# Attention steps moved inside the last MLP group, and the first rows scaled from a contiguous copy

## The edit

1. Prologue. ScalarE copies the strided phases of the samples to a contiguous buffer `xd` while VectorE computes the variances. The reciprocal and the root are done in two halves, the root writes `rd` in the phases' order, and VectorE multiplies `xd` by `rd` (`scale_apart`) in place of two strided operands.
2. In each group the fourth broadcast of the roots (`RB`) is issued ahead of the row stores of place 2.
3. MLP. The split of the features for the group after next (`split_f`) follows the last first-layer chunk instead of ending the group, and in groups 4, 8 and 12 the first weighted sum waits until the second is due.
4. Group 15. Its four chunks use banks 7 and 2, so banks 0 and 1 are free. The tail's first scores, their maxima and Exp (`probs`), the transposes of the probabilities and their copies are issued between these chunks, through `PRIMED`; other tail steps are issued earlier too. The sigmoid of the second half of the clips, and the two VectorE pieces around it, come later in the tail's first round.
5. Buffers. `HF` is split in two, and `mx` and `prob_sums` lie elsewhere, so that nothing in use is overwritten.

```diff
--- before.py
+++ after.py
...
@@ -525,9 +530,9 @@
             if has(g, "batch"):
                 roots_stored(g)
             rows(1)
-            wides(0, 3)
+            wides(0, 4)
             rows(2)
-            wides(3, 5)
+            wides(4, 5)
             rows(3)
             wides(5, 7)
             rows(4)
@@ -627,12 +632,29 @@
             nc.scalar.activation(row_slot(m)[:, 0, :], ps[:, m % 3, :], ACT.Copy).then_inc(high_ready, 1)
 
         def roots(group):
-            act.wait_ge(inv_ready, group + 1)
+            act.wait_ge(inv_ready, group)
             nc.scalar.activation(rstd0[:, :], var0[:, :], ACT.Sqrt).then_inc(rstd_ready, 1)
 
+        def taken_apart(k):
+            nc.scalar.activation(xd[:, k].rearrange("p (r q) -> p r q", r=4), phases(k), ACT.Copy).then_inc(s.apart, 1)
+
+        def root_half(h):
+            act.wait_ge(s.inv_half, h + 1)
+            q = slice(h * CH // 8, (h + 1) * CH // 8)
+            ins = nc.scalar.activation(rd[:, :].rearrange("p (r q) -> p r q", r=4)[:, :, q],
+                                       var0[:, :].rearrange("p (q r) -> p r q", r=4)[:, :, q], ACT.Sqrt)
+            if h:
+                ins.then_inc(rstd_ready, 1)
+
+        act.wait_ge(x_in, 16)
         for j in range(NSTEP):
             turned_out(j)
-        roots(0)
+            if j:
+                taken_apart(j - 1)
+        for k in range(NSTEP - 1, K0):
+            taken_apart(k)
+        for h in range(2):
+            root_half(h)
         for m in range(NTAP):
             high(m)
 
@@ -818,10 +840,28 @@
             at = row_slot(m)
             nc.vector.tensor_tensor(at[:, 1, :], ps[:, m % 3, :], at[:, 0, :].bitcast(F32), ALU.subtract).then_inc(low_ready, 1)
 
-        pull(inverse(0), 2)
+        def inverse_half(h):
+            cols_of = slice(h * CH // 2, (h + 1) * CH // 2)
+            nc.vector.reciprocal(var0[:, cols_of], rstd0[:, cols_of]).then_inc(s.inv_half, 1)
+
+        def scale_apart(m):
+            if m == 0:
+                dve.wait_ge(rstd_ready, 1)
+            if m >= 3:
+                dve.wait_ge(low_ready, m - 2)
+            if m < K0:
+                dve.wait_ge(s.apart, m + 1)
+                nc.vector.tensor_tensor(ps[:, m % 3, :], xd[:, m], rd[:, :], ALU.mult).then_inc(scaled, 1)
+            else:
+                nc.vector.tensor_copy(ps[:, m % 3, :], rd[:, :]).then_inc(scaled, 1)
+
+        dve.wait_ge(var_ready, NSTEP)
+        chain(nc.vector.tensor_scalar(rstd0[:, :], var0[:, :], 1.0 / (P - 1), EPS, ALU.mult, ALU.add))
+        for h in range(2):
+            inverse_half(h)
         for m in range(NTAP + 1):
             if m < NTAP:
-                scale(m)
+                scale_apart(m)
             if m:
                 low(m - 1)
 
@@ -1196,12 +1236,16 @@
 
 def z_bank(n):
 
-    return (0, 1, 7)[n % 3]
+    return (0, 1, 7)[n % 3] if n < mlp_before(NG - 1) else (7, 2)[n % 2]
 
 
 def bank_free(n):
 
-    return max(n - 2, 0)
+    last = mlp_before(NG - 1)
+    if n < last:
+        return max(n - 2, 0)
+    before = [m for m in range(n) if z_bank(m) == z_bank(n)]
+    return before[-1] + 1 if before else last
 
 
 MLP_CHUNKS = mlp_before(NG - 1) + KC
@@ -1280,10 +1324,11 @@
     nc.gpsimd.tensor_tensor(sb["WM"][:, q % SLOTS], E3[:, :, 0, :], E3[:, :, 1, :], ALU.subtract).then_inc(wm_ready, 1)
 
 
-PRIMED = {"tensor": {(12, 1): 2, (12, 4): 2, (13, 0): 2, (13, 1): 2, (13, 4): 2, (13, 7): 2, (14, 3): 2, (14, 6): 2},
-          "vector": {(12, 2): 2, (12, 5): 2, (12, 7): 2, (13, 1): 2, (13, 3): 2, (13, 5): 2, (13, 6): 2, (13, 7): 2,
-                     (14, 7): 2},
-          "scalar": {(13, 2): 2, (14, 0): 2, (14, 4): 2}}
+PRIMED = {"tensor": {(11, 1): 2, (11, 5): 2, (12, 3): 2, (12, 4): 2, (13, 0): 2, (13, 4): 2, (14, 1): 2, (14, 5): 2,
+                     (15, 0): 4, (15, 1): 2, (15, 2): 2, (15, 3): 2},
+          "vector": {(11, 3): 2, (11, 7): 2, (12, 1): 2, (12, 4): 2, (12, 7): 2, (13, 1): 2, (13, 3): 2, (13, 4): 2,
+                     (14, 7): 2, (15, 1): 2, (15, 2): 4},
+          "scalar": {(12, 5): 2, (13, 5): 2, (14, 3): 2, (15, 1): 2, (15, 2): 2, (15, 3): 2}}
 
 
 def importance_mlp(nc, a, sb, s, bank):
@@ -1445,13 +1490,17 @@
             for j, (layer, k) in enumerate(mlp_order(i)):
                 if layer == 1:
                     split_z(mlp_before(i) + j, i + 1, k)
+                elif (i and i % SUMS == 0) and k == 0:
+                    pass
                 else:
+                    if (i and i % SUMS == 0) and k == 1:
+                        weigh(i, 0)
                     weigh(i, k)
                 if (i, j) == (9, 1):
                     importance_add(nc, dve, half, sb, s)
                 if (i, j) == (9, 6):
                     importance_cumulate(nc, dve, half, sb)
-                if j + 1 == len(mlp_order(i)) and i + 2 < NG:
+                if (layer, k) == (1, KC - 1) and i + 2 < NG:
                     split_f(i + 2)
                 pull(tail_steps, PRIMED["vector"].get((i, j), 0))
                 yield
@@ -1509,7 +1558,7 @@
                             importance_turn(nc, pe, half, sb, first_banks(bank))
                         pull(tail_steps, PRIMED["tensor"].get((i, j), 0))
                     yield
-        pull(tail_steps, 2 * W)
+        pull(tail_steps, 2)
         logits(NG // SUMS - 1)
 
     return Engines(sync, gpsimd, scalar, vector, tensor)
...
@@ -1678,14 +1727,14 @@
             for q in groups(k, "first"):
                 first(q)
                 yield
+            for q in groups(k, "experts"):
+                hidden0(q)
+                yield
+            for q in groups(k, "second"):
+                probs_t(q)
+                yield
             if k == 0:
                 importance_sigmoid(nc, act, half, sb)
-            for q in groups(k, "experts"):
-                hidden0(q)
-                yield
-            for q in groups(k, "second"):
-                probs_t(q)
-                yield
             for q in groups(k, "experts"):
                 hidden(0, q)
                 yield
@@ -1792,8 +1841,6 @@
             for q in groups(k, "front"):
                 features(q)
                 yield
-            if k == 0:
-                importance_add(nc, dve, half, sb, s)
             for q in groups(k, "first"):
                 moments_first(q)
                 less_mean(0, H0, q)
@@ -1805,7 +1852,7 @@
                 layer_norm(0, q)
                 yield
             if k == 0:
-                importance_cumulate(nc, dve, half, sb)
+                importance_add(nc, dve, half, sb, s)
             for q in groups(k, "second"):
                 residual(q)
                 yield
@@ -1813,6 +1860,8 @@
                 moments_second(q)
                 less_mean(1, H1, q)
                 yield
+            if k == 0:
+                importance_cumulate(nc, dve, half, sb)
             for q in groups(k, "front"):
                 norm_pooled(q)
                 yield
@@ -1878,7 +1927,7 @@
         def scores(turn, q):
             one = (turn + q) % 2
             if turn == 0:
-                pe.wait_ge(s.z_gelu, MLP_CHUNKS)
+                pe.wait_ge(s.z_gelu, mlp_before(NG - 1))
                 pe.wait_ge(qk_ready, 2 * q + 2)
                 until(pe, h1_ready, q - W + 1)
             else:
...
```

More of the change, by code:

```diff
@@ L150 @@
         ("prod", [P, 2, STEP_T * K0], F32), ("red", [P, 2, STEP_T], F32), ("var0", [P, CH], F32), ("rstd0", [P, CH], F32))
+FRONT = (("xd", [P, K0, CH], F32), ("rd", [P, CH], F32))
 SET_ROWS = (("S", [P, SR, 2, CH], F32R), ("ps", [P, 3, CH], F32))
@@ L157 @@
 FIRST_FREE = NSETS * SET * 3 // 4 // GS - LOOP_FROM
-TAIL_LATE_FIRST = (("HF", [P, SLOTS, 3, GS, P], F32), ("PR", [P, SLOTS, GS, P], F32), ("H1", [P, SLOTS, GS, D], F32),
-                   ("mx", [P, SLOTS, 2, GS], F32), ("prob_sums", [P, SLOTS, GS], F32))
+TAIL_LATE_FIRST = (("HF0", [P, SLOTS // 2, 3, GS, P], F32), ("gap5", [P, DM], F32), ("PR", [P, SLOTS, GS, P], F32),
+                   ("HF1", [P, SLOTS // 2, 3, GS, P], F32), ("H1", [P, SLOTS, GS, D], F32))
 TAIL_EARLY_FIRST = (("XT", [P, SLOTS, 2, 2, P], F32), ("QK", [P, SLOTS, 2, 2, P], F32), ("Vt", [P, SLOTS, GS, D + 1], F32))
@@ L170 @@
                      ("cs", [B, T3 + 1], F32), ("isum", [B, 2], F32), ("iota", [P, D + 1], F32), ("route", [1, B], I32),
-                     ("b3", [B, 1], F32), ("power", [P, GS], F32))
+                     ("b3", [B, 1], F32), ("power", [P, GS], F32), ("mx", [P, SLOTS, 2, GS], F32), ("prob_sums", [P, SLOTS, GS], F32))
 def row_bytes(table):
@@ L187, in skip @@
     def skip(at, name, size):
-        at.enter_context(nc.sbuf_tensor(name, [P, size // 4], F32))
+        if size:
+            at.enter_context(nc.sbuf_tensor(name, [P, size // 4], F32))
     with ExitStack() as at:
-        skip(at, "gap3", FIRST_FREE * GS * T3 * 4)
+        lay(at, FRONT)
+        skip(at, "gap3", FIRST_FREE * GS * T3 * 4 - row_bytes(FRONT))
         lay(at, SETS)
@@ L308, in __init__ @@
```

(18 more changed lines are left out.)

## The computation

```python
h = relu(cnorm(conv(x, w0, b0, stride=5)))         # 2048 steps; then conv1, 2, 3: 512, 256, 128 steps
f = transpose(h)                                   # 64 clips, 128 steps, 128 channels
z = gelu(f @ mlp_w1 + b1)                          # 128 -> 512
z = gelu(z @ mlp_w2 + b2)                          # 512 -> 512
imp = sigmoid(z @ mlp_w3 + b3) + 1e-5              # one weight for each time step
imp = imp / sum(imp) * 64
cs = cumsum(imp)                                   # pooling weights wmat come from cs
h = relu(cnorm(einsum('btn,btc->bnc', wmat, f)))
h = h + attention(layernorm(h))                    # softmax(Q K / sqrt(d)) V, one head for each clip
h = h + experts(layernorm(h), route_id)            # in, two routed layers with a shared part, out
```

## Baseline

| what | value |
|---|---|
| measured, median of 3 runs | 1086.37 us (1084.98 to 1088.91) |
| the profiled execution's own time | 1088.19 us |
| its span in the profile | 1086.4 us |
| TensorE (PE) busy over the span | 1014.5 us (93%) |
| VectorE (DVE) / ScalarE (ACT) / GpSimd (POOL) busy | 776.9 / 608.8 / 330.5 us |
| prologue up to the first matmul of the first convolution | 0 to 42.25 us, PE busy 17.61 us of 43.00 |
| DMA queues, stretch 30 to 33 us | busy share 0.86, 288 GB/s |
| MLP behind the convolutions, 700 to 928.3 us | PE busy 217.4 of 228.3 us |
| first round of the tail, 928.3 to 951.6 us | PE busy 17.86, DVE 19.17, ACT 11.21 of 23.30 us |

### One profiled run, no edit

The page is one execution under the profiler, slowest core; times in us unless marked ns, Lnnn a source line. Parts: engine busy times, 40 slices in busy tenths (PEclk is TensorE's granted clock), DMA queues, the critical chain, the costliest instruction groups (busy, mean ns, idle before and its releaser), DMA issues.

```text
span 1086.4 us, 15985 instructions
## 1 busy us (share of the span) xinstructions
PE 1014.5 (93%) x5004; PEld 793.4 (73%) x5004; DVE 776.9 (72%) x1717; ACT 608.8 (56%) x1147; POOL 330.5 (30%) x753
## 2 busy tenths in 40 slices
PE   6499999999999999999999998889999999799998
PEld 5378777777767877776777785666877677578887
DVE  6857777687786777777666778765556676799982
ACT  2345667566576566666656666643344333476765
POOL 1112344223343222333322230104002413387831
PEclk9699999999999999999999999999999999899998
DMA  2612245313425322435332321120000000122322
GB/s 68 171 31 70 74 124 152 80 41 99 111 87 151 98 51 70 128 111 144 95 84 53 87 79 50 50 94 18 1 1 1 1 2 1 55 60 70 85 74 55
DMA packets 62417, 77.98 MB, mean 72 GB/s; under 512 B 16201, under 2 KB 44716, under 8 KB 59836
## 3 DMA queue, kind: packets, MB, share of 16 engines
q1 hardware_dynamic: 57084, 60.10, 19.3%
q0 software_dynamic: 4960, 16.77, 6.2%
q10 hardware_dynamic: 288, 0.08, 0.0%
HBM read 54.51 MB, written 13.93 MB: 63 GB/s over the span
## 4 chain that ended last, share of the span: by engine, by line
PE 57%; DVE 20%; issue 7%; DMA 7%; ACT 6%; POOL 2%; SPq 1%; DVEq 0%; ACTq 0%; POOLq 0%
PE bank L1055 22%; PE bank L1472 15%; PE bank L1080 5%; DMA RB<-roots 5%; PE bank L1037 3%; DVE N L862 3%; DVE A L881 2%; PE bank L1105 2%; PE bank L1924 2%; DVE A L852 2%; DVE iv L960 2%; DVE ps L801 1%; PE bank L1016 1%; DVE st L1708 1%; DVE A L883 1%
## 5 line engine op out<-in xcount | busy, mean ns | idle before, releaser
L1055 PE MATMUL bank<-A,wc 128*128 128x512 f32 x1536 | 406.9, 399 | 1.9 <-DVE A L852 1.9
L1055 PEld LDWEIGHTS bank<-A,wc 128*128 128x128 f32 x1536 | 286.1, 189 | 79.1 <-issue 15.1
L852 DVE SCALAR_TENSOR_TENSOR A<-bank,A 128x512 fp32r<-128x512 f32 x256 | 170.9, 683 | 117.1 <-ACT A L643 115.2
L643 ACT ACTIVATE A<-bank 128x512 fp32r<-128x512 f32 x256 | 148.7, 598 | 92.5 <-PE bank L1037 89.5
L1472 PE MATMUL bank<-A,R 128*128 128x512 f32 x768 | 184.9, 395 | 5.8 <-ACT Y L1375 4.1
L1472 PEld LDWEIGHTS bank<-A,R 128*128 128x128 f32 x768 | 144.3, 189 | 44.3 <-ACT Y L1375 6.2
L1080 PE MATMUL bank<-A,wc 128*128 128x512 f32 x576 | 153.8, 402 | 14.9 <-DVE A L883 14.9
L1080 PEld LDWEIGHTS bank<-A,wc 128*128 128x128 f32 x576 | 106.0, 188 | 49.2 <-DVE A L883 25.7
L1037 PE MATMUL bank<-R,W 128*128 128x512 f32 x256 | 101.1, 399 | 20.8 <-DMA R<-scratch 20.8
L654 ACT ACTIVATE Y<-bank,bc 128x512 f32<-128x512 f32 x112 | 76.9, 686 | 71.9 <-PE bank L1055 49.5
L1375 ACT ACTIVATE Y<-bank,cols 128x512 f32<-128x512 f32 x64 | 43.9, 688 | 121.0 <-PE bank L1472 121.0
(11 more groups left out here) (162 smaller groups left out, 1323.0 us busy)
## 6 DMA issues: line engine op xcount, KB each, us to landing
RB<-roots SPq DMA_DIRECT2D x112, 256.0 KB, 4.1
scratch<-S SPq DMA_DIRECT2D x44, 256.0 KB, 2.5
R<-scratch POOLq DMA_DIRECT2D x62, 176.0 KB, 3.4
GW<-wx SPq DMA_DIRECT2D x64, 129.0 KB, 2.2
R<-scratch POOLq DMA_DIRECT2D x62, 88.0 KB, 3.7
xs<-in_xpad SPq DMA_DIRECT2D x4, 642.5 KB, 6.6
wx<-in_wr SPq DMA_DIRECT2D x1, 2064.0 KB
out<-O SPq DMA_DIRECT2D x16, 128.0 KB, 2.0
```

Of the source, the lines that this page charges most:

```text
L643: nc.scalar.activation(A0[:, slot, 0, r, 1:T1 + 1], P0[r][:, :], ACT.Relu).then_inc(h0_high, 1)
L852: nc.vector.scalar_tensor_tensor(A0[:, slot, 1, r, 1:T1 + 1], P0[r][:, :], 0.0, A0[:, slot, 0, r, 1:T1 + 1].bitcast(F32), ALU.max, ALU.sub ...
L1055: mm = nc.tensor.matmul(conv_bank(g, s)[:, :], wc1[:, w, tap, :], A0[:, s % 2, x, r, o:o + T1], start=(n == 0), stop=(n == 23))
```

## Timing with the edit

The kernel needs nearly the same time, 0.49% more.

The changed kernel takes 1092.85 us, median of 20 runs (1088.75 to 1099.15); the kernel before takes 1088.06 us over 20 runs (1084.98 to 1090.41). The ratio is 1.0049, 95% interval 1.0037 to 1.0062: slower by about half a per cent, where 0.6% faster was forecast. (The forecast set out from 1086.37 us, the median of three runs; over 20 runs the same kernel takes 1.7 us more.) The profiled execution's own time is 1092.42 us, its span 1090.6 us; its mean granted clock is 0.972 of full speed against 0.978 in the profile before.

A forecast was written before the change was run, and what follows sets the result against it. TensorE was taken to pace most of the span, so only its gaps could give time. Terms of 2.0 + 2.5 + 1.0 + 0.5 = 6.0 us off 1086.37 us gave 1080.4 us, range 1074.5 to 1085.0.

The forecast's parts named there:

- the wide rows sent earlier give perhaps 0.5 us: Broadcasts of the roots in each group: issuing them earlier was counted as a gain of perhaps 0.5 us.
- outside the prologue, the MLP and the tail's first round TensorE has no gaps: Whole kernel: TensorE paces most of the span, so only gaps in those three places can give time; no size given.
- 5.5 us counted for the prologue, the MLP and the round behind it: Three terms of the sum: prologue 2.0 us, MLP 2.5 us, group 15 with the tail's first round 1.0 us.
- The prologue: counted 2.0 us: Prologue: contiguous multiplies save 0.26 us per tap, 2.6 us for ten; of 2.8 us, 2.0 us counted, as stores may trail.
- the 2.8 that the prediction began with: Prologue: full gain before any discount, 2.6 us from ten contiguous multiplies and some 0.2 us from halving the root.
- Halving the root, counted at 0.2 us: Prologue: doing the root in halves adds some 0.2 us of gain.
- as the prediction feared: End of the prologue: stores already hold the DMA queues at 0.86 of their time, so they may now trail.
- The MLP: counted 2.5 us: MLP: earlier split features shorten TensorE's waits of 2.3 and 1.8 us; 2.5 of the 4.1 us counted.
- The end of the MLP and the first round of the tail: counted a gain of 1.0 us: Group 15 and tail's first round: scores and Exp move inside the group; VectorE's remaining work ends only about 1 us earlier.
- the last weighted sum would stand on VectorE behind features and moments: Group 15: the last sum queues on VectorE behind features and moments, so the logits come about 5 us later.
- The price of the extra table loads on ScalarE: Group 15: Exp between two Gelus costs two table loads, 2.6 us, one load being 1.28 us.
- the strongest way to the slower side: Group 15 and behind: Exp and loads hold the last Gelus, losing 8 us or more against 5 gained: about 1090 us.

## Review

### Why the prediction was wrong

**The main cause.** The kernel became slower because one broadcast was moved ahead of three row stores. The moved broadcast must wait for a free buffer, and with it now wait the stores behind it, which used to go out early: in group 6 at 291.38 us, 1.6 us ahead of VectorE's first multiply into `N`; now at 296.59, 1.1 us behind the start of that multiply. There they stand directly ahead of the fifth broadcast. So in groups 2, 6 and 10 TensorE, which had waited 0.85, 1.23 and 1.43 us, waited 2.04, 2.24 and 2.09 us. Behind two of these waits its clock fell from 2.4 to 1.2 GHz for 3.4 us (ten matmuls in the time of sixteen). With that reorder alone, the kernel before took 1091.46 us (ratio 1.0034, 1.0017 to 1.0050); with all of the change but the reorder it took 1088.78 us (1.0000, 0.9983 to 1.0018); all of it together was measured at 1.0049 (1.0037 to 1.0062). That the reorder made the kernel slower is shown; that the rest gave nothing is the second half of the miss, and it stands further below.

**The step that failed: "the wide rows sent earlier give perhaps 0.5 us".** The wide rows are the broadcasts. The prediction saw that the fourth broadcast came earlier and priced that alone. It did not ask what then stood ahead of the next one. The fourth indeed came sooner, VectorE waiting 0.26 us for it in group 6 where it had waited 1.50; the fifth made it wait 2.07 us, nearer to TensorE's need. The sum had no term for the stores at all, and where 0.5 us of gain was counted the reorder alone lost 3.5 us by the medians (1.8 to 5.4 by the interval). It also rested on the view that outside the prologue, the MLP and the tail's first round TensorE has no gaps; in the convolutions it was idle 13.5 of 603.1 us. With all five broadcasts ahead of the stores the waits fell to about 1 us and the kernel took 1086.29 us (0.9971, 0.9948 to 0.9994), which shows that the stores between were the trouble. The Trainium skill's page "DMA: Bandwidth & Descriptors", section "Queues, rings and completion order", says that on each DMA engine the descriptors of one such queue are consumed in ring order. The traces agree: with three stores of 256 KB ahead of it, the fifth broadcast left VectorE waiting 2.07 us, and without them no broadcast of that group more than 0.51 us.

**The second step that failed: 5.5 us counted for the prologue, the MLP and the round behind it.** With all of the change but the reorder the kernel took as long as before (1.0000, 0.9983 to 1.0018, so at most 1.9 us less), where these three terms should have given 5.5 us. In the traces the gaps were moved and not closed: from the MLP's first matmul to the second round of the tail TensorE was idle 22.9 us of 302.5 before and 22.8 us of 302.8 after. The parts of it follow below.

**What was missing: the clock.** The prediction treated waits as adding up one by one, and TensorE's clock as given. In the convolutions the three waits grew by 2.9 us in sum (6.4 against 3.5), but shorter waits behind them went, so TensorE was idle only 1.5 us longer (15.0 against 13.5) of the 6.2 us by which the stretch grew. The other 4.7 us are busy time for the same matmuls (594.4 against 589.6), so clock. Six matmuls fewer in 3.4 us are an estimated 1.3 us for each low stretch (3.4 us for sixteen matmuls, so 0.21 us for one). Two of the three (306.1 and 466.5 us) stand behind the long waits, 2.6 us together; with the idle time that makes 4.1 us for the reorder, by this estimate. The third, at 77.4 us, follows a wait that was there before, and the change doesn't explain it: two kernels without the reorder had it too. The rest, about 0.7 us, is at the start of the convolutions, where the clock rose later (see the prologue). When seven useless matmuls filled the long wait, with the data as late as in the changed kernel, no low stretch was left in the convolutions and the kernel took 1090.62 us (1.0011, 0.9989 to 1.0032). The Trainium skill's page "TensorE: Matmul & The Clock Gate", section "What's actually happening", tells that a gate passes a share of the clock's pulses by how busy TensorE has been. The traces agree in the main: 1.2 GHz after a stretch with 1.16 of 3.40 us busy, 2.4 GHz when the wait was filled; but in group 2 of the changed kernel the clock stayed at 2.4 GHz behind a wait of 2.04 us.

**The prologue: counted 2.0 us, traced 1.0 at its end and 0.3 a little later.** The mechanism was right for the multiply. From contiguous operands the multiply takes 0.42 us busy in place of 0.67, and a pair of multiply and low part starts every 0.67 us in place of 0.92:

```profile
24.94 0.43 ACT L644 ACTIVATE rd<-var 128x128 f32<-128x128 f32 x1 [0.38 <-DVE var L845]
...
26.64 0.42 DVE L854 TENSOR_TENSOR ps<-xd,rd 128x256 f32<-128x256 f32 x1
...
33.09 0.43 DVE L841 TENSOR_TENSOR S<-ps,S 128x256 fp32r<-128x256 f32 x1 [0.20 <-ACT S L632]
...
37.02 1.47 SPq L511 DMA_DIRECT2D R<-scratch  x4
...
41.23 2.05 PE L1077 MATMUL bank<-R,W 128*128 128x512 f32 x4 [19.64 <-DMA R<-scratch]
```

VectorE ends its last low part at 33.5 us, 1.9 us earlier than before, not the 2.8 that the prediction began with. Halving the root, counted at 0.2 us, gave nothing: half a root in the new order took 0.43 us on ScalarE, as long as the whole one before (0.42), and from the end of the variances to the first multiply it is 2.58 us, against 2.56. The copies on ScalarE made the variances 0.2 us later (22.81 against 22.62), and at the end ScalarE waits for the stores to free a slot (0.9 us in three waits; before, none). The reads of `R` start at 37.02, only 1.0 us earlier than their 38.06, and the first matmul at 41.23 against 42.25. The stores set the end, as the prediction feared. And most of the last 1.0 us goes to the clock: TensorE starts earlier, but its clock rises at about 46.7 us where it had risen at 46.1, and the same two matmuls behind that show a lead of 0.3 us. Before and after:

```profile
49.31 0.38 PE L1004 MATMUL bank<-ident,xs 128*85 128x128 f32 x2
...
49.01 0.38 PE L1044 MATMUL bank<-ident,xs 128*85 128x128 f32 x2
```

When the clock rises differs from trace to trace (3.5 to 6.5 us behind the first of these matmuls in the eight kernels), so this is not to be put down to the change. Alone, this part was measured at 1.0003 (0.9986 to 1.0019): nothing that shows.

**The MLP: counted 2.5 us, traced 3.6.** The waits of 2.3 and 1.8 us for the split features are gone, and the stretch from the MLP's first matmul to group 13 takes 237.4 us, not 241.0, with 17 matmuls of the tail in it that had come later before. The mechanism was right, and the size too small.

**The end of the MLP and the first round of the tail: counted a gain of 1.0 us, traced a loss of 3.9.** The longest of TensorE's waits (engine, line, what it waited for: us in total, times, longest), before from 880 to 951 us and after from 880 to 956 us, both just past the start of the second round. Before:

```profile
PE bank L1860 <- DVE Xa L1776: 2.9, 4, 1.2
PE bank L1896 <- ACT PR L1648: 2.1, 2, 1.7
PE bank L1903 <- ACT PT L1655: 1.6, 1, 1.6
```

After:

```profile
PE bank L1909 <- DVE Xa L1825: 3.8, 3, 2.9
PE bank L1534 <- DVE raw L1475: 2.9, 1, 2.9
```

The waits for Exp and for the copied probabilities (`PR`, `PT`) are gone, as intended, 3.7 us of them, and the two of 2.9 us have come in their place. From one matmul in group 13 to the first scores of the second round TensorE is idle 8.9 us against 7.0, and busy 56.5 us against 54.5 with 16 matmuls fewer, so half of the 3.9 us is idle time, and half is busy time, for fewer matmuls at a lower clock.

The prediction did foresee that the last weighted sum would stand on VectorE behind features and moments:

```profile
930.38 2.18 ACT L1697 ACTIVATE PR<-bank,mx 128x128 f32<-128x128 f32 x8 [0.33 <-DVE mx L1801]
...
932.58 1.28 ACT L1420 ACT_TABLE_LOAD   x1
...
934.59 0.75 DVE L1475 SCALAR_TENSOR_TENSOR raw<-Y,cols,raw 128x512 f32<-128x512 f32 x1 [3.45 <-ACT Y L1420]
...
939.38 0.75 DVE L1475 SCALAR_TENSOR_TENSOR raw<-Y,cols,raw 128x512 f32<-128x512 f32 x1
...
940.18 1.17 PE L1534 MATMUL bank<-raw,one 128*1 128x512 f32 x8 [2.92 <-DVE raw L1475]
...
945.50 0.22 DVE L1270 COPY impn<-LG 32x128 f32<-32x128 f32 x1 [2.68 <-DMA LG<-raw]
```

The logits' copy comes at 945.50 us, 10.5 later than before, and 9.0 later counted from that matmul in group 13; it had counted 5. It did not foresee the other wait, of 2.9 us in group 13: the new `PRIMED` sends TensorE to transpose the normalised features (`Xa`) before VectorE has made them. VectorE's two multiplies into `Xa` took 2.01 us there, where the same pair took 0.76 us at 941.80:

```profile
893.50 2.01 DVE L1825 TENSOR_TENSOR Xa<-Xa,sd 128x256 f32<-128x256 f32 x2
...
894.38 0.44 PE L1909 MATMUL bank<-ident,Xa 128*128 128x128 f32 x2 [2.87 <-DVE Xa L1825]
```

The granted clock over this stretch is 0.90 where it was 0.94. So the part behind the convolutions gives in the MLP and gives back here; alone it was measured at 0.9998 (0.9981 to 1.0015). The price of the extra table loads on ScalarE was read rightly at 1.28 us each. TensorE has no wait for a Gelu in this stretch, but VectorE has: the matmuls of the last chunk but one end at 931.66, its Gelu runs only at 933.87, behind Exp and the load, and VectorE stands 3.45 us before it can add it (934.59). The copies of the features, the moments and the last sum (939.38), for which TensorE waits 2.92 us, come behind that on VectorE. So the Exp between the Gelus may have a part in that wait; no run separates it.

The sentence that named the strongest way to the slower side had about the right time (1090 us) by luck: it looked for the loss in group 15 and behind it, and that part alone was not slower.

**What stays open.** The split of the 6.2 us of the convolutions (1.5 idle, 4.7 clock) is read from one trace before and one after; the kernel with the reorder alone gives about the same (1.4 and 4.2). No run separates it in the measured times, since the filled wait put matmuls of its own in the way. Each kernel has one trace, and where the low stretches fall differs between them.

### What to carry to other kernels

When an issue is moved ahead on a queue, price also the transfer that now stands behind what was jumped over, and ask whether the moved one must wait for a buffer, since all behind it on the queue then waits too. And look at the longest single wait, not only at the sum: in this kernel the three waits around 2 us cost 1.5 us as idle time and an estimated 2.6 us more as time at half the clock, which is more than any rearranged stage gave in the measured time. A stage that has gaps deserves reading even where TensorE is busy 98% of it.

### What the runs showed of the hardware that was not expected

- A single wait of 1.8 to 2.2 us in TensorE was followed by 1.2 GHz for 3.4 us in five of the six such waits of the two kernels that have them; the waits of 0.98, 1.05 and 1.30 us in the same places were not. It is no fixed rule. The same wait of 2.54 to 2.56 us for the same Gelu early in the MLP stands in the traces of all eight kernels: in six the clock fell within 1 us of its end, in the kernel before and in the one with only the part behind the convolutions it did not. And the same two waits of 1.13 to 1.14 us and 0.47 us, at about 76 and 77 us, were followed by the low clock in three of the eight.
- The spread between runs of one kernel goes with the clock, though not strictly: of the changed kernel's 20 runs the fastest took 1088.75 us at a mean granted clock of 0.978, the slowest 1099.15 us at 0.967, and one at 1096.22 us had 0.971.
- On ScalarE a copy of 128x256 from the strided samples took 0.72 us, against 0.42 us for one from contiguous data (the high parts, `S<-ps`):

```profile
11.26 0.72 ACT L639 ACTIVATE xd<-xs 128x256 f32<-128x256 f32 x1
```
